# The last three chunks of the expert sum added on VectorE alone, the last two in halves

### What does this kernel compute?

```python
def _L1_ffn_ref(x, router_w, w1, w2, w3):
    ...
    topk_probs, topk_idx = jax.lax.top_k(probs, TOP_K)
    topk_probs = topk_probs / (jnp.sum(topk_probs, axis=-1, keepdims=True) + 1e-09)
    onehot = jax.nn.one_hot(topk_idx, N_EXPERTS, dtype=flat.dtype)
    gates = jnp.einsum('nk,nke->ne', topk_probs, onehot)
    h1 = jnp.einsum('nc,ehc->neh', flat, w1)
    h3 = jnp.einsum('nc,ehc->neh', flat, w3)
    h = jax.nn.silu(h1) * h3
    y = jnp.einsum('neh,ech->nec', h, w2)
    out = jnp.einsum('ne,nec->nc', gates, y)
    return out.reshape(B, T, C)

def reference(...):
    ...
    t = t + _L1_ffn_ref(_ln_t(t), L1_ffn_router_w, L1_ffn_w1, L1_ffn_w2, L1_ffn_w3)
    x = _from_tokens(t, x)
    return x
```

### Which lines change?

The number of scatter semaphores goes from 16 to 8. Chunk 13 is no longer added within the slots; VectorE adds both results of it after its last slot, and SyncE stores it after the loads of the last chunks. Chunks 14 and 15 are loaded in four halves of two tiles, each with a semaphore of its own; VectorE adds both results of a half with four operations, and ScalarE and SyncE store the halves in turn. Stores 10 to 12 are issued ahead of the wait for the last scatter. ScalarE and GpSimd do no arithmetic on chunks 13 to 15.

```diff
--- before.py
+++ after.py
@@ -1799,13 +1799,15 @@
             YR, CHUNKS = 8, TOK // CHUNK
             y = [res[:, r * 2 * CT:(r + 1) * 2 * CT, :].rearrange("p (j k) c -> p j k c", k=2) for r in range(YR)]
             arrived = [sem(f"arrived{r}", ph) for r in range(YR)]
-            stored = [sem(f"stored{r}", ph) for r in range(YR)]
+            stored = sem("stored", ph)
+            stored_late = sem("stored_late", ph)
             mixed_t = mixed[0:2 * TOK, :].rearrange("(n p j k) c -> n p j k c", p=P, j=CT, k=2)
             S = {name: sem("e_" + name, ph) for name in
                  ("x_turned", "x_high", "x_low", "h1", "h3", "silu", "h_ready", "h_turned", "ht_ready", "last_ready", "y", "y_ready", "y_free",
-                  "place_picked", "gate", "first", "scaled", "both")}
+                  "place_picked", "gate", "first", "scaled", "both", "one_added", "late")}
             loaded = [sem(f"xg_loaded{r}", ph) for r in range(R)]
-            scattered = [sem(f"scattered{r}", ph) for r in range(RY)]
+            RS = 8
+            scattered = [sem(f"scattered{r}", ph) for r in range(RS)]
             xb, hb, yb = banks[0], banks[1], banks[2:4]
             h1b, h3b = banks[4:6], banks[6:8]
 
@@ -1821,6 +1823,16 @@
                 tiles_at[ADD_AT + t * 43 // (EARLY * CT)].append(t)
             first_slot = [min(n for n in tiles_at if c * CT in tiles_at[n]) for c in range(EARLY)]
             load_at = {min(first_slot[c] + 5, SLOTS - 1): c for c in range(EARLY)}
+            HALF = CT // 2
+            LATE = [(c, h) for c in range(EARLY, CHUNKS) for h in range(2)]
+            arrived_late = [[sem(f"arrived_late{c}{h}", ph) for h in range(2)] for c in range(CHUNKS - EARLY)]
+            BY_POOL = EARLY - 1
+
+            def store_half(eng, c, h):
+                eng.wait_ge(S["late"], 2 * (c - EARLY) + h + 2)
+                a = c * CT + h * HALF
+                eng.dma_start(out_t[:, a:a + HALF, :], tok[:, a:a + HALF, :]).then_inc(stored_late, 16)
+
             remaining = [(b, j, k) for b in range(FIRST, BATCH) for j in range(BT) for k in range(2)]
 
             def w(eng, name, n):
@@ -1836,8 +1848,8 @@
                             sp.wait_ge(dispatched[r], 16 * 2 * BT * len(range(r, images, NX)))
 
                     def all_scattered(slots):
-                        for r in range(RY):
-                            sp.wait_ge(scattered[r], 16 * len(range(r, slots, RY)))
+                        for r in range(RS):
+                            sp.wait_ge(scattered[r], 16 * len(range(r, slots, RS)))
 
                     def load(c):
                         if c >= YR:
@@ -1846,7 +1858,7 @@
 
                     def store(c):
                         sp.wait_ge(S["both"], c + 1)
-                        sp.dma_start(out_t[:, c * CT:(c + 1) * CT, :], tok[:, c * CT:(c + 1) * CT, :]).then_inc(stored[c % YR], 16)
+                        sp.dma_start(out_t[:, c * CT:(c + 1) * CT, :], tok[:, c * CT:(c + 1) * CT, :]).then_inc(stored, 16)
 
                     all_dispatched(FIRST)
                     for n in range(SLOTS):
@@ -1870,13 +1882,18 @@
                         if n in range(R, R + EXPERTS):
                             a = sp.value_load(tail[0:1, n - R:n - R + 1], min_val=0, max_val=EMPTY - P)
                             sp.dma_start(xs[bass.ds(a, P), :], spare[:, n - R, :]).then_inc(filled, 16)
+                    for c in range(EARLY - 4, EARLY - 1):
+                        store(c)
                     all_scattered(SLOTS)
-                    for c in range(EARLY, CHUNKS):
-                        load(c)
-                    for c in range(EARLY - 4, EARLY):
-                        store(c)
-                    for r in range(YR):
-                        sp.wait_ge(stored[r], 16 * len(range(r, CHUNKS, YR)))
+                    for c, h in LATE:
+                        a = h * HALF
+                        sp.dma_start(y[c % YR][:, a:a + HALF, :, :], mixed_t[c][:, a:a + HALF, :, :]).then_inc(arrived_late[c - EARLY][h], 16)
+                    sp.wait_ge(S["late"], 1)
+                    sp.dma_start(out_t[:, BY_POOL * CT:EARLY * CT, :], tok[:, BY_POOL * CT:EARLY * CT, :]).then_inc(stored, 16)
+                    for c, h in LATE[1::2]:
+                        store_half(sp, c, h)
+                    sp.wait_ge(stored, 16 * EARLY)
+                    sp.wait_ge(stored_late, 16 * len(LATE))
 
                 @block.gpsimd
                 def _(pool):
@@ -1884,9 +1901,9 @@
                         w(pool, "place_picked", n)
                         w(pool, "y_ready", n)
                         pool.indirect_dma_start(mixed, bass.IndirectOffsetOnAxis(sidx[n % RY][:, :], 0), yt[n % RY][:, :], None
-                                                ).then_inc(scattered[n % RY], 16)
+                                                ).then_inc(scattered[n % RS], 16)
                         if n >= FREE:
-                            pool.wait_ge(scattered[(n - FREE) % RY], 16 * ((n - FREE) // RY + 1))
+                            pool.wait_ge(scattered[(n - FREE) % RS], 16 * ((n - FREE) // RS + 1))
                             pool.sem_inc(S["y_free"], 1)
 
                     def add(c):
@@ -1905,12 +1922,10 @@
                         scatter(n)
 
                         for t in tiles_at[n - 1] if n else []:
-                            if t % CT == CT - 1:
+                            if t % CT == CT - 1 and t // CT < BY_POOL:
                                 add(t // CT)
-                    for r in range(RY):
-                        pool.wait_ge(scattered[r], 16 * len(range(r, SLOTS, RY)))
-                    for c in range(EARLY - 1, CHUNKS):
-                        add(c)
+                    for r in range(RS):
+                        pool.wait_ge(scattered[r], 16 * len(range(r, SLOTS, RS)))
 
                 @block.tensor
                 def _(pe):
@@ -2000,10 +2015,6 @@
                         ins = act.activation(y[c % YR][:, j, 1, :], y[c % YR][:, j, 1, :], ACT.Identity, scale=gates[:, t, 1:2])
                         if j == CT - 1:
                             ins.then_inc(S["scaled"], 1)
-
-                    def store(c):
-                        act.wait_ge(S["both"], c + 1)
-                        act.dma_start(out_t[:, c * CT:(c + 1) * CT, :], tok[:, c * CT:(c + 1) * CT, :]).then_inc(stored[c % YR], 16)
 
                     act.preload_act_table(ACT.Silu)
                     for n in range(-3, SLOTS):
@@ -2018,14 +2029,11 @@
                             w(act, "y_free", n)
                             act.activation(yt[n % RY][:, :], yb[n % 2][:, 0:P], ACT.Copy).then_inc(S["y_ready"], 1)
                         for t in tiles_at[n] if n >= 0 else []:
-                            scale(*divmod(t, CT))
-                    for c in range(EARLY, CHUNKS):
-                        for j in range(CT):
-                            scale(c, j)
-                    for c in range(EARLY, CHUNKS):
-                        store(c)
-                    for r in range(YR):
-                        act.wait_ge(stored[r], 16 * len(range(r, CHUNKS, YR)))
+                            if t // CT < BY_POOL:
+                                scale(*divmod(t, CT))
+                    for c, h in LATE[0::2]:
+                        store_half(act, c, h)
+                    act.wait_ge(stored_late, 16 * len(LATE))
 
                 @block.vector
                 def _(dve):
@@ -2075,6 +2083,18 @@
                         if j == CT - 1:
                             ins.then_inc(S["first"], 1)
 
+                    def add_both(ts, first):
+
+                        for k, t in enumerate(ts):
+                            c, j = divmod(t, CT)
+                            dve.scalar_tensor_tensor(tok[:, t, :], y[c % YR][:, j, 0, :], gates[:, t, 0:1], tok[:, t, :],
+                                                     ALU.mult, ALU.add).then_inc(S["one_added"], 1)
+                        for k, t in enumerate(ts):
+                            c, j = divmod(t, CT)
+                            w(dve, "one_added", first + k)
+                            ins = dve.scalar_tensor_tensor(tok[:, t, :], y[c % YR][:, j, 1, :], gates[:, t, 1:2], tok[:, t, :], ALU.mult, ALU.add)
+                        ins.then_inc(S["late"], 1)
+
                     for n in range(-3, SLOTS):
                         if n + 3 < SLOTS:
                             split_x(n + 3)
@@ -2090,10 +2110,14 @@
                         if n in range(GATES_AT, GATES_AT + 5):
                             gates_part(n - GATES_AT)
                         for t in tiles_at[n] if n >= 0 else []:
-                            add_first(*divmod(t, CT))
-                    for c in range(EARLY, CHUNKS):
-                        for j in range(CT):
-                            add_first(c, j)
+                            if t // CT < BY_POOL:
+                                add_first(*divmod(t, CT))
```

(6 more changed lines are left out.)

### Where does the old version spend its time?

The page is one execution under the profiler, slowest core; times in us unless marked ns, Lnnn a source line. Parts: engine busy times, 40 slices in busy tenths (PEclk is TensorE's granted clock), DMA queues, the critical chain, the costliest instruction groups (busy, mean ns, idle before and its releaser), DMA issues. The chain is left out here.

```text
span 893.1 us, 20361 instructions
## 1 busy us (share of the span) xinstructions
PE 759.7 (85%) x5338; PEld 645.8 (72%) x5338; DVE 596.6 (67%) x1975; ACT 459.0 (51%) x1287; POOL 492.7 (55%) x577
## 2 busy tenths in 40 slices
PE   4888998547988888958999997399999999999990
PEld 3333333246988888946898886389999999999990
DVE  5799888765667777741477677346666666688882
ACT  3233342046666666626766655145555555576661
POOL 1111121044677788866348887557777764466663
PEclk9899999978899999977999998589999999999995
DMA  6010000040000000000201111144333332356644
GB/s 181 28 46 23 23 0 0 1 125 1 2 1 1 2 1 1 2 0 1 64 23 46 43 47 54 33 117 102 85 88 88 86 85 64 91 161 172 178 146 126
DMA packets 60040, 52.23 MB, mean 58 GB/s; under 512 B 9548, under 2 KB 53284, under 8 KB 59940
## 3 DMA queue, kind: packets, MB, share of 16 engines
q1 hardware_dynamic: 49856, 32.96, 14.1%
q0 software_dynamic: 8448, 17.45, 5.8%
q10 hardware_dynamic: 1636, 0.60, 0.2%
HBM read 28.29 MB, written 22.69 MB: 57 GB/s over the span
## 5 line engine op out<-in xcount | busy, mean ns | idle before, releaser
L1886 POOL DMA_INDIRECT mixed<-yt,sidx x136 | 131.0, 963 | 86.6 <-ACT yt L2019 52.2
L1273 POOL DMA_INDIRECT xs<-hx,didx x128 | 124.4, 972 | 42.1 <-issue 31.7
L1961 PE MATMUL bank<-w2T,hmt 128*128 (+1 forms) x816 | 113.7, 275 | 0.0
L626 DVE TENSOR_TENSOR res<-bank,norm 128x512 f32<-128x512 f32 x144 | 95.1, 685 | 19.6 <-PE bank L378 17.8
L1961 PEld LDWEIGHTS bank<-w2T,hmt 128*128 128x128 f32 (+1 forms) x816 | 101.7, 191 | 0.2
L2041 DVE TENSOR_TENSOR hm<-bank,sl 128x342 f32<-128x342 f32 x136 | 69.9, 514 | 39.6 <-ACT sl L1986 35.2
L476 POOL TENSOR_TENSOR redu<-redu_full,redu 32x512 fp32r<-32x512 f32 x16 | 20.2, 1276 | 129.7 <-ACT redu L448 129.7
L2035 DVE TENSOR_TENSOR xl<-bank,xh 128x128 fp32r<-128x128 f32 x136 | 39.5, 290 | 58.4 <-ACT xh L1981 58.2
L378 PEld LDWEIGHTS bank<-redu,w_taps 128*128 128x128 f32 x144 | 24.8, 190 | 73.5 <-DVE res L626 44.9
L378 PE MATMUL bank<-redu,w_taps 128*128 128x512 f32 x144 | 63.2, 478 | 15.8 <-DVE res L626 14.1
L1986 ACT ACTIVATE sl<-bank 128x342 f32<-128x342 f32 x136 | 62.1, 457 | 16.7 <-PE bank L1943 5.6
(11 more groups left out here) (296 smaller groups left out, 2080.4 us busy)
## 6 DMA issues: line engine op xcount, KB each, us to landing
xg<-xs SPq DMA_DIRECT2D x136, 65.0 KB
res<-mixed SPq DMA_DIRECT2D x16, 512.0 KB, 4.2
stage<-in_x SPq DMA_DIRECT2D x8, 512.0 KB, 4.0
out<-tok SPq DMA_DIRECT2D x14, 256.0 KB, 4.3
mixed<-yt,sidx POOLq DMA_INDIRECT x136, 3.1
xs<-hx,didx POOLq DMA_INDIRECT x128
res<-in_L_ffn_w SPq DMA_DIRECT2D x1, 1364.0 KB, 6.4
raw<-in_L_ffn_w SPq DMA_DIRECT2D x8, 128.0 KB
```

The costliest lines, as they stand in the source:

```text
L626: dve.tensor_tensor(prod[t].rearrange("p (h w) -> p h w", w=SIDE), tapb[g % TB][:, :].rearrange("p (h w) -> p h w", w=SIDE), norm[s][:, 16 ...
L1273: pool.indirect_dma_start(xs, bass.IndirectOffsetOnAxis(didx[b % NX][:, j, k:k + 1], 0), hx[b % NX][:, j, :], None).then_inc(dispatched[b ...
L1886: pool.indirect_dma_start(mixed, bass.IndirectOffsetOnAxis(sidx[n % RY][:, :], 0), yt[n % RY][:, :], None).then_inc(scattered[n % RY], 16)
L1961: ins = pe.matmul(yb[n % 2][:, 0:P], hmt[n % 2][0:m, k, :], w2T[0:m, c], start=(k == 0), stop=(k == len(HT) - 1))
```

### How fast was the old version?

| | before |
|---|---|
| time, median of 3 runs (lowest, highest) | 895.41 us (894.57, 895.7) |
| the profiled execution: its time, its span | 894.97 us, 893.1 us |
| TensorE busy | 759.7 us, 85% |
| VectorE busy | 596.6 us, 67% |
| ScalarE busy | 459.0 us, 51% |
| GpSimd busy | 492.7 us, 55% |
| loads of chunks, 512 KB each | 16, median 4.2 us from issue to landing |
| stores from SyncE, 256 KB each | 14, median 4.3 us |
| granted TensorE clock, mean | 0.939 |

### What did the forecast say?

The prediction took the end to be bound by a chain of queue waits, load, scaling, GpSimd addition and last store, then by VectorE; 1.6, 0.4, 0.2 and 0.3 us sum to about 2.5, giving 892.9 us, range 891.6 to 894.7.

### Did it help?

New time over old: 0.9918, so faster.

The changed kernel took 887.9 us, the median of 6 runs (887.25 to 890.54), against 895.56 us for the kernel before in 6 runs (894.57 to 898.36). The ratio is 0.9918 with a 95% interval from 0.9898 to 0.9938, so the gain is 5.6 to 9.1 us. The forecast was 892.9 us with a range of 891.6 to 894.7.

The account below looks back on a forecast made before the run.

Parts of the forecast that it names:

- What follows the last bytes stays: End of the kernel, behind the last store's bytes: claimed to stay as before, with no gain counted there.
- The sum of 2.5 us: Whole gain: 1.6 us to the last store's issue, perhaps 0.4 smaller store, 0.2 scatters, some 0.3 lighter slots.
- VectorE's chain ends earlier: After the last scatter: VectorE's 16 operations end near 883.6, against the last store issued at 885.22; 1.6 us gained.
- the 1.25 us supposed: VectorE's late additions: four operations with a wait in each group take 1.25 us, all 16 take 5.0 us.
- one half following the other without a gap: VectorE on chunks 14 and 15: from the first half's landing near 878.6, 5.0 us of operations end near 883.6.
- three stores, 768 KB: DMA engines behind the last loads: three stores go out earlier, freeing about 2 us at 317 GB/s.
- The smaller last store: End of the kernel: the last store is half as large, perhaps 0.4 us less.
- The 0.3 us from lighter slots: Last slots, which chunk 13 leaves: some 0.3 us gained.
- the 0.2 us from an earlier last scatter: Last slots: with chunk 13 gone from them, the last scatter may come 0.2 us earlier.
- The 0.35 us from 8 instead of 16 scatter semaphores: Store queue before the load of chunks 14 and 15: waits from 875.81 to 876.24 shrink by about 0.35 us.
- The way to the slower side: VectorE operations cost 0.45 us, early stores delay last scatters 1 us: last issue 886.8, giving 897.0 us; chance slower 0.04.

### Why was the prediction wrong?

The main cause of the 7.7 us gained is the exit of GpSimd. When an engine's part of the block is over, its sequencer runs a DRAIN. In the kernel before GpSimd's last work was the final addition (until 885.19 us), and its DRAIN ended 7.7 us later, at 892.9 us, 5.1 us after the queues had seen the last stores land. The change gives GpSimd nothing after the last scatter; its DRAIN takes 7.64 us, from 878.1 to 885.7 us, beside the loads and VectorE's additions. Leaving the DRAIN out of the kernel before, with nothing else changed, gave 889.73 us instead of 895.86. Moving only the three late additions to VectorE gave 889.48. Holding GpSimd in the changed kernel until the last addition brought it from 887.9 back to 893.56. Leaving the DRAIN out of the changed kernel, where it is hidden, gave 887.21, no difference that the runs can tell. Why GpSimd's exit takes 7.64 us is not shown.

The prediction went as follows, point by point.

- "What follows the last bytes stays" was the step that failed. The prediction took what stands between the landing of the last store (887.6) and the end of the span (893.1), 5.5 us, for a fixed cost. Of it 5.1 us was the wait for GpSimd's DRAIN, and the change moves what starts it. The sum of 2.5 us had no term for that; with 5.1 us more it is 7.6 us, beside the 7.7 us measured at the medians.
- That VectorE's chain ends earlier was right, and the size near. The prediction gave 1.6 us less up to the last store's issue; measured from the last scatter it was 0.75 us less (11.65 to 10.9). Four VectorE operations cost about 1.06 us (halves began at 882.68, 883.74 and 884.79), less than the 1.25 us supposed. Against it, the last scatter took 2.77 us to land instead of 2.24 us, and the second half of chunk 14 came at 882.66, so that VectorE, ready at 881.67, stood for 1.02 us. The forecast had one half following the other without a gap. In the profiled executions with GpSimd held and without the DRAIN that gap was 0 and 0.23 us. The prediction also took three stores, 768 KB, for about 2 us at 317 GB/s; it is 2.4 to 2.5 us.
- The smaller last store was forecast at 0.4 us less, and 0.5 us fits the profiles: SyncE had seen the last store land at 887.8, 1.9 us after VectorE's last operation ended; before, ScalarE saw its last store land at 887.6, 2.4 us after the issue.
- The 0.3 us from lighter slots and the 0.2 us from an earlier last scatter can't be told. From first to last scatter it was 282.96 us before and 282.67 us after, but the same stretch varied from 282.6 to 283.3 us over the six kernels, and the 283.3 us was that of the changed kernel without the DRAIN.
- The 0.35 us from 8 instead of 16 scatter semaphores is borne out: the load is issued at 877.88, 0.09 us after the last scatter had landed, where before it was 0.43 us (875.81 to 876.24). All three profiles with 16 semaphores have 0.43 us there, all three with 8 have 0.09.
- The way to the slower side did not come about: it wanted 0.45 us for a VectorE operation and the last scatters 1 us later, and the operations took about 0.27 us (a quarter of 1.06).

So the terms that the sum did have were sound in total, though not one by one. With GpSimd's DRAIN left out of both kernels, the one with the change took 887.21 us and the one without it 889.73: 2.5 us at the medians of four runs each, the size of the forecast, and 1.5 us between their fastest runs. With GpSimd held, where the DRAIN stands last as before, 1.0 to 2.8 us of the gain are left by the interval. The halves, the early stores and the fewer semaphores were not tried one by one; how the 2.5 us divide among them is read from single profiled executions alone.

The cost could be read before the change. The timeline of the kernel before shows the same engine where the previous block ends and the last one begins (columns as in the other timelines), and the line of that previous block has its closing instructions:

```profile
571.74 0.20 POOL L1620 COPY res<-cst 128x8 f32<-128x8 f32 x1
579.54 0.98 POOL L1273 DMA_INDIRECT xs<-hx,didx  x1 [7.60 <-POOLq L1364]
```

```profile
L1364 POOLq DRAIN  x1: 17175/17175/17175, 561.4 to 561.4; - x1
...
L1364 ACTq DRAIN  x1: 1696/1696/1696, 571.7 to 571.7; - x1
L1364 DVEq DRAIN  x1: 19/19/19, 572.8 to 572.8; - x1
L1364 SPq EVENT_SEMAPHORE  x1: 17/17/17, 578.7 to 578.7; - x1
```

GpSimd stood still for 7.60 us. Its DRAIN ended at 578.6 (561.4 plus 17.2), 6.6 us after its last copy (until 571.94) and 5.2 us after the last DRAIN of the others, ScalarE's (until 573.4). So the same exit holds up the whole kernel a second time, between two blocks. The change leaves that alone, and no run here tried what it is worth. And at the end of the span there were 7.9 us behind the last store's issue, of which its landing explains 2.4.

The Trainium skill, page "VectorE: DVE Perf Modes", section "The DRAIN you can't avoid", tells of two kinds of DRAIN: one behind every VectorE operation, and one from the preamble and postamble around the kernel, about 12 ns on all five engines. The DRAINs here carry a line of the kernel and close its block, so they are neither. SyncE's (7 ns) and ScalarE's (14 ns) are near the second kind in size, GpSimd's (7644 ns) is not.

What stays open is why the last scatter took 0.5 us longer to land in the changed kernel and with GpSimd held (GpSimd's record 1.50 us in both), but not in the changed kernel without the DRAIN (2.25 us to land, a record of 0.97 us). VectorE's chunk 13 additions ran beside it in all three, so they alone don't explain it. That was seen in one profiled execution of each.

### What carries over to other kernels?

Look at what stands between the last bytes of the last store and the end of the span, by the closing lines of each engine's sequencer and not by the busy rows. Here the gap belonged to one engine, and moving that engine's last instruction moved it. An engine with a costly exit should get its last work early: here GpSimd's three late additions took about 1.26 us each, and their place at the end cost 5.1 us more. When a change ends an engine's part of a stage sooner, price the exit as a term of the sum, also where the engine's share of the work is small.

### What was not expected of the hardware?

- GpSimd's DRAIN at the closing of a block took 7.64 us in each of the three kernels where GpSimd only waited on semaphores beforehand: the changed one, the changed one with GpSimd held, and the kernel before with its three late additions on VectorE (7644 ns each time), whether its record began 0.3 us after the last scatter had landed (the changed kernel) or more than 7 us after (GpSimd held). At the end of the previous block it ended 6.6 us after GpSimd's last work. Its record can begin while that work still runs (883.9, beside an addition until 885.19 us), so its cost is counted from the end of the work. SyncE's took 7 ns and ScalarE's 14 ns.
- Its cost shows only if it is last: with the DRAIN starting at 877.0 (the three additions moved) the block closed 0.4 us after SyncE had seen the last store land (887.1 and 887.5), with it starting at 883.7 (GpSimd held) it closed 6.2 us after (885.3 and 891.5).
- In the last slots a VectorE operation on 128x1 elements took 0.20 to 0.29 us, but 1.17 to 2.00 us in all 13 cases in which it ran into one of GpSimd's 13 additions of about 1.3 us there, and each time it ended 0.02 to 0.04 us after the addition. What holds it is not shown. The kernel before, timeline:

```profile
870.01 2.00 DVE L2088 SCALAR_TENSOR_TENSOR sidx<-xg,expert_f 128x1 uint32<-128x1 f32 x1
...
870.71 1.27 POOL L1896 TENSOR_TENSOR tok<-tok,res 128x512 f32<-128x512 f32 x1
```
